# One more split block in the first column group, three blocks of its degrees on GpSimd, and reordered small steps on VectorE

**Profiler page.** How to read it: one execution, slowest core, us unless ns; L and a number is a source line. 1 busy time by engine, 2 the same in 40 slices (tenths; PEclk the granted TensorE clock), 3 DMA queues, 4 the chain that set the end, 5 groups by cost and what they waited for, 6 DMA issues and landing times.

```text
span 791.4 us, 14909 instructions
## 1 busy us (share of the span) xinstructions
PE 783.2 (99%) x4728; PEld 690.6 (87%) x4728; DVE 761.8 (96%) x687; ACT 524.6 (66%) x858; POOL 555.3 (70%) x285
## 2 busy tenths in 40 slices
PE   8999999999999999999999999999999999999997
PEld 7989999999888888888888888888888888888886
DVE  6999989998999999999999999999999999999998
ACT  4899888886766566566576656656667655665562
POOL 2423333332376889999959669999996768999994
PEclk9999999999999999999999999999999999999999
DMA  9999999999999999999999999999999999999991
GB/s 352 382 403 411 381 364 345 341 333 348 330 345 342 349 376 356 356 373 365 359 340 343 341 329 407 366 354 364 356 358 335 342 345 346 391 360 366 360 347 54
DMA packets 51825, 277.27 MB, mean 350 GB/s; under 512 B 4368, under 2 KB 18448, under 8 KB 19024
## 3 DMA queue, kind: packets, MB, share of 16 engines
q1 hardware_dynamic: 51792, 276.84, 95.5%
HBM read 272.63 MB, written 4.19 MB: 350 GB/s over the span
## 4 chain that ended last, share of the span: by engine, by line
PE 86%; DVE 7%; issue 3%; DMA 2%; ACT 1%; POOL 0%; SPq 0%; DVEq 0%; POOLq 0%; ACTq 0%
PE sums L861 57%; PE sums L837 28%; DVE sums L648 3%; DMA adj_raw<-in_adj_dram 2%; DVE adj_lo L630 2%; DVE x_sb L672 1%; PE sums L903 1%; ACT adj_hi L378 0%; PE sums L918 0%; POOL rstd L302 0%; DVE stats L580 0%; DVE inv_finite L665 0%; DVE sums L640 0%; SPq L234 0%; DVE h_all L614 0%
## 5 line engine op out<-in xcount | busy, mean ns | idle before, releaser
L295 POOL TENSOR_TENSOR deg_pool<-deg_pool,adj_raw 128x512 f32<-128x512 f32 (+1 forms) x252 | 531.5, 2109 | 210.5 <-DVE adj_lo L630 124.3
L378 ACT ACTIVATE adj_hi<-adj_raw 128x1536 fp32r<-128x1536 f32 (+1 forms) x256 | 366.9, 1433 | 246.5 <-PE sums L861 231.8
L630 DVE TENSOR_TENSOR adj_lo<-adj_raw,adj_hi 128x1536 fp32r<-128x1536 f32 (+1 forms) x256 | 437.7, 1710 | 11.9 <-ACT adj_hi L378 9.6
L861 PE MATMUL sums<-adj_hi,h_fixed 128*128 128x512 f32 (+1 forms) x1536 | 411.3, 401 | 1.0 <-ACT h_fixed L383 1.0
L837 PEld LDWEIGHTS sums<-h_all,adj_raw 128*128 128x128 f32 x2304 | 292.0, 191 | 18.5 <-DMA adj_raw<-in_adj_dram 0.4
L861 PEld LDWEIGHTS sums<-adj_hi,h_fixed 128*128 128x128 f32 x1536 | 265.5, 189 | 43.8 <-ACT adj_hi L378 1.1
L648 DVE TENSOR_TENSOR sums<-adj_raw,sums 128x1024 f32<-128x1024 f32 x248 | 302.5, 1220 | 0.1
L837 PE MATMUL sums<-h_all,adj_raw 128*128 (+1 forms) x2304 | 298.4, 275 | 0.1
L861 PE MATMUL sums<-adj_lo,h_fixed 128*128 128x512 f32 (+1 forms) x768 | 212.0, 382 | 1.5 <-DVE adj_lo L630 1.4
L861 PEld LDWEIGHTS sums<-adj_lo,h_fixed 128*128 128x128 f32 x768 | 139.8, 188 | 31.6 <-DVE adj_lo L630 3.2
L383 ACT ACTIVATE h_fixed<-h_all 128x256 fp32r (+1 forms) x254 | 101.2, 401 | 0.1
(11 more groups left out here) (48 smaller groups left out, 111.6 us busy)
## 6 DMA issues: line engine op xcount, KB each, us to landing
adj_raw<-in_adj_dram SPq DMA_DIRECT2D x256, 1024.0 KB, 5.3
out_dram<-x_sb SPq DMA_DIRECT2D x3, 1024.0 KB, 8.5
x_sb<-in_x_dram SPq DMA_DIRECT2D x2, 768.0 KB, 9.6
x_sb<-in_x_dram SPq DMA_DIRECT2D x3, 384.0 KB, 12.9
out_dram<-x_sb SPq DMA_DIRECT2D x6, 128.0 KB, 1.9
x_sb<-in_x_dram SPq DMA_DIRECT2D x1, 256.0 KB, 2.7
out_dram<-x_sb SPq DMA_DIRECT2D x1, 256.0 KB, 2.4
x_sb<-in_x_dram SPq DMA_DIRECT2D x1, 0.5 KB, 9.3
```

Source lines behind the costliest of these rows:

```text
L295: nc.gpsimd.tensor_tensor(part, part, adj_cols, ALU.add).then_inc(pool_added, 1)
L378: nc.scalar.activation(adj_hi[:, s, 0:split_cols(g)], adj_raw[:, slot(g, i, k, RAW), 0:split_cols(g)], ACT.Copy).then_inc(hi_ready, 1)
L630: nc.vector.tensor_tensor(adj_lo[:, s, 0:cols], adj_raw[:, raw, 0:cols], adj_hi[:, s, 0:cols].bitcast(F32), ALU.subtract).then_inc(lo_read ...
L861: mm = nc.tensor.matmul(sums[:, SPLIT_BANK0 + b, 0:w], weights, moving[:, s, c:c + w], start=first and p == 0, stop=last and p == 2, skip_ ...
```

**Starting point.**

| what | value |
|---|---|
| median of 3 runs | 793.44 us (792.61 to 794.94) |
| the profiled execution's own time | 793.21 us |
| its span in the profile | 791.4 us, granted TensorE clock 1.00 |
| PE, PEld busy | 783.2 us (99%), 690.6 us (87%) |
| DVE, ACT, POOL busy | 761.8 us (96%), 524.6 us (66%), 555.3 us (70%) |
| chain that ended last | PE 86%, DVE 7%, issue 3%, DMA 2% |
| DMA | 277.27 MB, mean 350 GB/s |

**Task.**

```python
# x: (8192, 128), adj: (8192, 8192), float32
h = jnp.maximum(_layernorm(x, axis=-1), 0.0)
msg = jnp.matmul(adj.T, h)
inv_deg = 1.0 / adj.sum(axis=0)
inv_deg = jnp.where(jnp.isinf(inv_deg), 0.0, inv_deg)
return x + msg * inv_deg[:, None]
```

**Modification.** Group 0 splits 11 blocks instead of 10, so that 5 instead of 6 are whole. GpSimd adds the degrees of 3 of these blocks instead of 2, which leaves VectorE 8 as before; from tile 16 on GpSimd waits for the tile's load and VectorE's preceding addition, no longer for `adj_lo`. Five whole blocks are no longer equal in their two PSUM banks (3 and 2), and so every group's whole blocks are copied and finished bank by bank, each bank with an inversion of its own. In VectorE's order of work the lower half of the head's `h` is made earlier, `negative_mean` comes one tile later, and the place where two additions follow each other is moved from tile 11 to tile 18. ScalarE's rounding of the third head tile no longer comes after its wait for `h_ready`.

```diff
@@ -34,21 +34,22 @@
     GROUPS = N // GROUP_COLS
     BLOCKS = GROUP_COLS // P
 
-    SPLIT = (10, 12, 12, 12)
+    SPLIT = (11, 12, 12, 12)
     WHOLE = tuple(BLOCKS - s for s in SPLIT)
     SUM_W = D + 1
     WHOLE_BANKS = 2
-    PER_BANK = tuple(w // WHOLE_BANKS for w in WHOLE)
+
+    PER_BANK = tuple((-(-w // 2), w // 2) for w in WHOLE)
     PER_ROUND = BANK // P
     ROUNDS = 3
 
-    POOL_BLOCKS = (2, 4, 4, 4)
+    POOL_BLOCKS = (3, 4, 4, 4)
     MAX_COLS = max(SPLIT) * P
     HEAD = TILES % RAW
     ITERS = TILES // RAW
     assert D == P and RAW == 6 and RING == 3 and HEAD == 4
     assert all(-(-s // PER_ROUND) == ROUNDS for s in SPLIT) and SPLIT_BANK0 + ROUNDS == WHOLE_BANK0
-    assert all(n * WHOLE_BANKS == w and n * SUM_W <= BANK for n, w in zip(PER_BANK, WHOLE))
+    assert all(n[0] * SUM_W <= BANK for n in PER_BANK)
     assert all((s - n) * P <= 2 * BANK for s, n in zip(SPLIT, POOL_BLOCKS))
     assert WHOLE_BANK0 + WHOLE_BANKS == DEGREE_BANK0
 
...
@@ -198,8 +199,8 @@
             else:
                 eng.wait_ge(fixed_ready, unit(g, i, k) + 1 - HALF)
 
-        def whole_bank_sums(g):
-            return sums[:, WHOLE_BANK0:WHOLE_BANK0 + WHOLE_BANKS, 0:PER_BANK[g] * SUM_W]
+        def whole_bank_sums(g, b):
+            return sums[:, WHOLE_BANK0 + b, 0:PER_BANK[g][b] * SUM_W]
 
         def degree_sums(g):
             flat = sums[:, DEGREE_BANK0:DEGREE_BANK0 + 2, :].rearrange("p b c -> p (b c)")
...
@@ -280,11 +281,14 @@
                 part = deg_pool[:, g % 2, 0:pool_cols(g)]
                 adj_cols = adj_raw[:, slot(g, i, k, RAW), 0:pool_cols(g)]
 
-                if g == 0:
+                if g == 0 and (i is None or isinstance(i, int)):
                     pool.wait_ge(lo_ready, unit(g, i, k) + 1)
                 else:
                     pool.wait_ge(adj_landed[slot(g, i, k, RAW)], 16 * uses(g, i, k))
                     wait_back(pool, deg_added, g, i, k, 1)
+                    if g == 0 and k == RAW - 1:
+
+                        wait_chunk(pool, h_ready, i + 1)
                 if i is None and k == 0:
                     if g >= 2:
 
@@ -324,7 +328,11 @@
                     chunk_scale(1)
             for k in range(RAW):
                 add_degrees(0, 0, k)
-            with pool.Fori(1, ITERS - 1) as i:
+            for k in range(RAW):
+                add_degrees(0, 1, k)
+                if k == 0:
+                    chunk_scale(2)
+            with pool.Fori(2, ITERS - 1) as i:
                 for k in range(RAW):
                     add_degrees(0, i, k)
                     if k == 0:
@@ -392,8 +400,9 @@
                 act.wait_ge(whole_final, g + 1)
                 if g > 0:
                     act.wait_ge(whole_finished, g)
-                nc.scalar.activation(whole_sums[:, :, 0:PER_BANK[g] * SUM_W], whole_bank_sums(g),
-                                     ACT.Copy).then_inc(whole_copied, 1)
+                for b in range(WHOLE_BANKS):
+                    nc.scalar.activation(whole_sums[:, b, 0:PER_BANK[g][b] * SUM_W], whole_bank_sums(g, b),
+                                         ACT.Copy).then_inc(whole_copied, 1)
 
             def copy_split(g):
                 if g > 0:
...
@@ -505,8 +514,9 @@
             nc.scalar.activation(h_rounded[:, 0:HALF, :], h_all[:, HALF:HEAD, 0:D],
                                  ACT.Copy).then_inc(rounded_ready, 1)
             round_adj(0, None, 1)
+            round_adj(0, None, 2)
             wait_chunk(act, h_ready, None)
-            round_and_fix(0, None, 2)
+            fix_h(0, None, 2)
             act.wait_ge(shift_ready, 1)
             normalise(0, 0, RAW // 2)
             round_and_fix(0, None, 3)
@@ -654,10 +664,10 @@
                 instruction.then_inc(inv_step, 1)
                 dve.wait_ge(inv_step, steps[0])
 
-            def inverse(reciprocals, b0, banks, per_bank):
+            def inverse(reciprocals, b0, blocks):
 
                 def used(values):
-                    return values[:, b0:b0 + banks * per_bank].rearrange("p (b j) -> p b j", j=per_bank)
+                    return values[:, b0:b0 + blocks]
 
                 reciprocals(used(inv_deg))
                 step(nc.vector.tensor_scalar(used(inv_clamped), used(inv_deg), FLT_MAX, -FLT_MAX,
@@ -674,23 +684,26 @@
                     op0=ALU.mult, op1=ALU.add)
 
             def finish_whole(g, bank_sums):
-                whole = bank_sums.rearrange("p b (j w) -> p b j w", w=SUM_W)
-
-                def reciprocals(to):
-                    step(nc.vector.reciprocal(to, whole[:, :, :, D]))
-
-                inverse(reciprocals, SPLIT[g], WHOLE_BANKS, PER_BANK[g])
-                for j in range(WHOLE[g]):
-                    last = finish_block(g, SPLIT[g] + j, whole[:, j // PER_BANK[g], j % PER_BANK[g], 0:D])
+                b0 = SPLIT[g]
+                for bank in range(WHOLE_BANKS):
+                    blocks = PER_BANK[g][bank]
+                    whole = bank_sums(bank).rearrange("p (j w) -> p j w", w=SUM_W)
+
+                    def reciprocals(to):
+                        step(nc.vector.reciprocal(to, whole[:, :, D]))
+
+                    inverse(reciprocals, b0, blocks)
+                    for j in range(blocks):
+                        last = finish_block(g, b0 + j, whole[:, j, 0:D])
+                    b0 += blocks
                 last.then_inc(whole_finished, 1)
 
             def inverse_split(g):
                 def reciprocals(to):
                     dve.wait_ge(degrees_read, ROUNDS * (g + 1))
-                    step(nc.vector.reciprocal(to, deg_sums[:, 0:SPLIT[g]].rearrange("p (b j) -> p b j",
-                                                                                    b=1)))
-
-                inverse(reciprocals, 0, 1, SPLIT[g])
+                    step(nc.vector.reciprocal(to, deg_sums[:, 0:SPLIT[g]]))
+
+                inverse(reciprocals, 0, SPLIT[g])
 
             def finish_round(g, r):
                 dve.wait_ge(turned, ROUNDS * g + r + 1)
@@ -703,8 +716,8 @@
             def finish_during(g, t):
 
                 if t == 2:
-                    dve.wait_ge(whole_copied, g + 1)
-                    finish_whole(g, whole_sums[:, :, 0:PER_BANK[g] * SUM_W])
+                    dve.wait_ge(whole_copied, WHOLE_BANKS * (g + 1))
+                    finish_whole(g, lambda b: whole_sums[:, b, 0:PER_BANK[g][b] * SUM_W])
                 if t == 11:
                     inverse_split(g)
                 if t in (13, 17, 21):
...
@@ -722,7 +735,8 @@
                 for k in range(RAW):
                     if next_h and k == 0:
                         variance(i + 1)
-                    if later_h and k == 1:
+                    if later_h and k == 2:
+
                         negative_mean(i + 2)
                     split_adj(0, i, k)
                     add_degrees(0, i, k)
@@ -745,6 +759,7 @@
             head_relu(1, relu_ready)
 
             split_adj(0, None, 0)
+            second_half_lo()
             dve.wait_ge(x_landed[1], 16)
             chunk_stats(0)
             dve.wait_ge(stats_ready, 1)
@@ -752,7 +767,6 @@
             head_scale(0)
             split_adj(0, None, 1)
             add_degrees(0, None, 0)
-            second_half_lo()
             split_adj(0, None, 2)
             add_degrees(0, None, 1)
             split_adj(0, None, 3)
...
@@ -780,16 +794,33 @@
             variance(2)
             split_adj(0, 1, 0)
             add_degrees(0, 0, 5)
-            negative_mean(3)
             split_adj(0, 1, 1)
             add_degrees(0, 1, 0)
+            negative_mean(3)
+            split_adj(0, 1, 2)
             add_degrees(0, 1, 1)
-            for k in range(2, RAW):
-                split_adj(0, 1, k)
-                add_degrees(0, 1, k)
+            split_adj(0, 1, 3)
+            add_degrees(0, 1, 2)
+            split_adj(0, 1, 4)
+            add_degrees(0, 1, 3)
+            chunk_h_lo(2)
+            split_adj(0, 1, 5)
+            add_degrees(0, 1, 4)
+            variance(3)
+            split_adj(0, 2, 0)
+            add_degrees(0, 1, 5)
+            split_adj(0, 2, 1)
+            add_degrees(0, 2, 0)
+            negative_mean(4)
+            split_adj(0, 2, 2)
+            add_degrees(0, 2, 1)
+            add_degrees(0, 2, 2)
+            for k in range(3, RAW):
+                split_adj(0, 2, k)
+                add_degrees(0, 2, k)
                 if k == 4:
-                    chunk_h_lo(2)
-            with dve.Fori(2, ITERS - 2) as i:
+                    chunk_h_lo(3)
+            with dve.Fori(3, ITERS - 2) as i:
                 first_iteration(i, True, True)
             first_iteration(ITERS - 2, True)
             first_iteration(ITERS - 1)
```

More of the change, by code:

```diff
@@ L97, in build_gnn_kernel @@
         split_sums = sb("split_sums", [P, MAX_COLS])
-        whole_sums = sb("whole_sums", [P, WHOLE_BANKS, max(PER_BANK) * SUM_W])
+        whole_sums = sb("whole_sums", [P, WHOLE_BANKS, max(n[0] for n in PER_BANK) * SUM_W])
```

(10 more changed lines are left out.)

**Estimate beforehand.** TensorE was taken to bind in group 0 from about 52 us, with VectorE nearly as full before. The terms -4.4 - 0.8 + 0.8 + 0.8 + 0.6 give -3.0 us: 790.4 us, between 787.4 and 793.6.

**After the run.** About level: a run takes 0.26% more time than it did.

The changed kernel takes 795.31 us (median of 20 runs, 794.55 to 797.05) against 793.17 us before (median of 20); the ratio is 1.0026 with a 95% interval of 1.0020 to 1.0033. It is slower by about 2.1 us, where 3 us less was forecast. The profiled execution took 794.81 us.

What follows compares the result with a forecast made beforehand.

Steps and rivals of the forecast that it cites:

- TensorE saves 0.07 us a tile, in all 64 tiles: 4.4 us: Group 0: a moved block takes 0.22 us off whole products, adds about 0.15 to split; 4.4 us less if TensorE binds.
- In the first 50 us another 0.8 us is won: First 50 us: later negative mean removes a 1.45 us wait once a chunk, head's lower half comes sooner; 0.8 us less.
- The second inversion costs 0.8 us at the end: Every group's finishing by banks: a second inversion of 0.82 us; 0.8 at the end, 0.8 at group 1's start, 0.6 later.
- TensorE in the chain: Two later groups: the chain shows TensorE and a little room, so the second inversion costs 0.6 us for both.
- The wait for `shift` matters only in the first 50 us: Group 0: VectorE's 1.45 us wait came once a chunk but cost TensorE time only in the first 50 us.
- The rival: Some 50 tiles: GpSimd's SBUF reads cost VectorE 0.3 us a tile; 7.5 us more, near 798 us; slower given 0.09.

**Why the prediction was wrong.**

The main cause of the slower kernel is the second inversion of a group's whole blocks, which finishing bank by bank brings: put alone into the kernel before, it cost 2.9 us, and taken out of the changed kernel it gave back 2.3 us and left the time of before (792.73 against 792.88 us). That cost was forecast nearly in full. What was to outweigh it did not come: the 11th split block, with the reordering that goes with it, is worth nothing that these medians show, since most of what TensorE saves is lost again in the first 22 tiles.

- *TensorE saves 0.07 us a tile, in all 64 tiles: 4.4 us* (64 times 0.07 is 4.5). The mechanism was right and the rate nearly so: 3.09 us a tile became 3.03, so 0.06 us, or 3.8 us in 64 tiles. From tile 22 to 64 this arrived in full, 2.5 us.
- *In the first 50 us another 0.8 us is won, because VectorE's wait for `shift` goes away.* This is the step that failed most. When TensorE started tile 22, it was 0.96 us behind the kernel before, where 22 tiles at 0.06 us and the 0.8 us should have put it 2.1 us ahead: 3.1 us of error. The wait did not go away either: VectorE's `neg_mean` still waited 0.44 us at 47.87 us (1.45 before) and then took 0.88 us itself instead of 0.17, and at 67.10 us it waited 1.42 us (1.36 before). The forecast weighed VectorE's 0.13 us a tile of added subtraction against its wait and left GpSimd's and ScalarE's added work out. In the trace after, GpSimd's addition of 384 columns takes 2.33 us where it starts with VectorE's subtraction (1.02 elsewhere), or it ends late and `rstd` behind it takes 2.76 us; `shift` then comes late, and ScalarE's rounding, VectorE's `neg_mean` and, in the end, TensorE wait. With one inversion a group, the changed kernel took 1.6 us less when GpSimd's third block was left out, and 2.2 us less when VectorE's eleventh was. Both are needed for this part of the loss; the two together were not taken away. Another part is ScalarE's: at tile 16 TensorE waited 1.12 us for its `h_fixed`, where before it did not wait, and with either load left out it still waited 1.13 and 1.07 us. ScalarE's longer rounding (1.37 us for 1.27) was not tried by itself, so its share stays open.

The changed kernel's timeline around 65 us shows this chain:

```profile
62.94 1.61 DVE L640 TENSOR_TENSOR adj_lo<-adj_raw,adj_hi 128x1408 fp32r<-128x1408 f32 x1
63.10 2.33 POOL L299 TENSOR_TENSOR deg_pool<-deg_pool,adj_raw 128x384 f32<-128x384 f32 x1 [2.86 <-DVE sums L658]
...
65.38 1.34 POOL L306 TENSOR_TENSOR rstd<-var_eps,minus_half 128x6 f32<-128x6 f32 x1
66.80 0.20 POOL L309 TENSOR_TENSOR shift<-neg_mean,rstd 128x6 f32<-128x6 f32 x1
...
67.03 1.38 ACT L386 ACTIVATE adj_hi<-adj_raw 128x1408 fp32r<-128x1408 f32 x1 [1.77 <-POOL shift L309]
67.10 0.90 DVE L613 TENSOR_SCALAR neg_mean<-row_sum 128x6 f32<-128x6 f32 x1 [1.42 <-POOL shift L309]
...
73.51 0.91 PE L891 MATMUL sums<-adj_lo,h_fixed 128*128 128x512 f32 x3 [0.34 <-DVE adj_lo L640]
```

- *The second inversion costs 0.8 us at the end, 0.8 at the first group change and 0.6 at the other two together, 2.2 in all.* The place and the mechanism were right; the last term was mis-sized. Alone in the kernel before, the second inversion cost 0.80, 0.80 and 0.74 us at the three changes and 0.5 us at the end, so 1.5 us at the two later changes and not 0.6. "TensorE in the chain" at the later changes was taken for room on VectorE, but a chain says only who came last, not by how much. At tile 22 of the third group the room was some 0.3 us (TensorE took up `adj_lo` 0.37 us after its end, and 0.05 us where it waited for it), and VectorE fell 0.97 us behind, not 0.8, since the split blocks' inversion took longer too.
- *The wait for `shift` matters only in the first 50 us.* True of the kernel before, and no longer true once the block is moved: before, a wait of 1.4 us stood in a chunk of VectorE's of 17.8 us against TensorE's 18.5. With the block alone moved, the wait (now 1.64 us a chunk) made VectorE's chunk 18.9 us against TensorE's 18.2, and the kernel took 798.08 us, 5.2 more than before. The reordering and GpSimd's new wait together save that; they are not a bonus of 0.8 us but what the block needs so as not to lose.
- *The rival: GpSimd, no longer held until `adj_lo` is made, makes VectorE lose 0.3 us a tile, and the kernel takes 798 us.* It was not seen. VectorE's subtraction took 1617 ns in the stretch from 40 to 200 us, 0.13 more than before for its 128 further columns; it is GpSimd that waited. With the old wait put back the kernel took 796.67 us, so the new wait is no loss.

The sum from the two traces, before to after: -3.8 us for the block, +2.3 lost again by tile 22, +2.4 at the three group changes, +0.6 at the end, which is the span's +1.5 us (792.9 for 791.4). The timed medians differ by 2.1 us; the profiled execution after was 0.5 us below its median. Against the forecast of -3.0 the traces are 4.5 us off: 3.1 in the first 22 tiles, 0.8 in the second inversion, 0.6 in the rate.

**What to carry to other kernels.**

Before booking a gain on the engine that sets the pace, add up the others' work in each repeating stretch (here a chunk of six tiles) with the new load: a wait that cost nothing in a chunk of 17.8 us against TensorE's 18.5 set the pace when the chunk became 18.9 us against 18.2. An engine that the chain of waits doesn't show can be a few tenths of a microsecond away from it; the time from the end of its output to the consumer's start, tile by tile, tells that (0.37 us here), and the chain doesn't. And where a change of shape makes a small sequence run twice on an engine that is behind, count it in full at each place: four short steps of 0.2 us, four times, cost the kernel before 2.9 us, when 64 tiles of saved products give 3.8.

**What the runs showed of the hardware.**

In the rows below, instructions of GpSimd and VectorE that both read two operands from SBUF did not run side by side but followed each other. GpSimd's addition of 384 columns took 1.02 us while VectorE was adding into PSUM (at 43.71 us; VectorE's addition ran from 43.54 to 44.77), and 2.33 us where it started 0.16 us after a subtraction with both operands in SBUF, most of its own 1.02 us falling behind the subtraction's end (64.55 us; GpSimd ended at 65.43). It goes the other way too: the comparison `inv_finite` took 1.13 us instead of 0.16 while GpSimd was adding (213.84 to 214.97 us; GpSimd's addition ran from 213.66 to 214.95).

```profile
213.66 1.29 POOL L299 TENSOR_TENSOR deg_pool<-deg_pool,adj_raw 128x512 f32<-128x512 f32 x1 [2.89 <-DVE sums L658]
```

The Trainium skill, page "SBUF — State Buffer", section "SBUF: two separate sides", says that the port pair which the two engines share is an exclusive lock held for the whole instruction, and that a VectorE instruction with two SBUF inputs takes it against a GpSimd instruction that reads SBUF. These two pairs of rows agree with that: 2.33 for 1.02 us, and 1.13 for 0.16.
